# Transposing loads in eight pieces, and weight sums stored product by product

## The edit

The transposing load of a group is cut into eight loads of 128 rows, each issued ahead of the h store of one of the first eight pairs of the group before (group 0 keeps its two loads). They count on a semaphore of their own. GpSimd's sums of y move from pairs 4 to 8 to pairs 9 to 11, and its sums of the down weights from pairs 9 and 10 to 5 and 6. The stored weight sums are laid out product by product in DRAM, so a partition's row is 2 KB there instead of 8 KB (wa) and 6 KB (wb).

```diff
-    wa_h = nc.dram_tensor("wa_scr", [NP, 128, 4, 2, 512], BF16, kind="Internal")
-    wb_h = nc.dram_tensor("wb_scr", [NP, 128, 3, 2, 512], BF16, kind="Internal")
+    wa_h = nc.dram_tensor("wa_scr", [NP, 4, 128, 2, 512], BF16, kind="Internal")
+    wb_h = nc.dram_tensor("wb_scr", [NP, 3, 128, 2, 512], BF16, kind="Internal")
...
-                g.dma_start(wa_h.ap()[p, :, 1:4], wsum[:, 0:3]).then_inc(s_wst, 16)
-                g.dma_start(wb_h.ap()[p, :, 1:3], wsum[:, 3:5]).then_inc(s_wst, 16)
+                g.dma_start(wa_h.ap()[p, 1:4].transpose([1, 0, 2, 3]), wsum[:, 0:3]).then_inc(s_wst, 16)
+                g.dma_start(wb_h.ap()[p, 1:3].transpose([1, 0, 2, 3]), wsum[:, 3:5]).then_inc(s_wst, 16)
...
-                        elif 4 <= p <= 8:
-                            if p == 4:
+                        elif p == 5 or p == 6:
+                            for k in range(3) if p == 5 else range(3, 5):
+                                wd_sum(grp, k)
+                        elif p >= 9:
+                            if p == 9:
                                 g.wait_ge(s_m7, NP * grp)
-                                g.wait_ge(s_fm, 32 * (grp + 2))
-                            y_sum(p - 4, grp + 1)
-                        elif p == 9 or p == 10:
-                            for k in range(3) if p == 9 else range(3, 5):
-                                wd_sum(grp, k)
+                                g.wait_ge(s_fmt, 128 * (grp + 1))
+                            for k in ((0, 1), (2, 3), (4,))[p - 9]:
+                                y_sum(k, grp + 1)
...
+            def yraw_tile(g, k):
+
+                rows = slice(1024 * g + 128 * k, 1024 * g + 128 * k + 128)
+                q.dma_start_transpose(sets[g % 2][0][:, k // 4, :, 128 * (k % 4):128 * (k % 4) + 128],
+                                      y1b_h.ap()[rows, :]).then_inc(s_fmt, 16)
...
-                    for half in range(2):
-                        yraw_load(g + 1, half)
...
                 for p in range(NP):
+                    if p < 8 and g + 1 < NG:
+                        yraw_tile(g + 1, p)
                     h_store(NP * g + p)
...
-                t.wait_ge(s_fm, 32 * (g + 1))
+                if g == 0:
+                    t.wait_ge(s_fm, 32)
+                else:
+                    t.wait_ge(s_fmt, 128 * g)
...
-                a.dma_start(wa[:, i % 2], wa_h.ap()[i % NP]).then_inc(s_wa[i % 2], 16)
+                a.dma_start(wa[:, i % 2], wa_h.ap()[i % NP].transpose([1, 0, 2, 3])).then_inc(s_wa[i % 2], 16)
...
-                a.dma_start(wb[:, i % 2], wb_h.ap()[i % NP]).then_inc(s_wb[i % 2], 16)
+                a.dma_start(wb[:, i % 2], wb_h.ap()[i % NP].transpose([1, 0, 2, 3])).then_inc(s_wb[i % 2], 16)
```

More of the change, by code:

```diff
@@ L157, in build_program @@
     s_fm, s_st = sem("y1fm_in"), many("out_st", 4)
+    s_fmt = sem("y1fm_tile_in")
     s_hw, s_hr = many("h_out", 2), many("h_in", 4)
@@ L301, in sums_store @@
             def sums_store(p):
-                g.dma_start(wa_h.ap()[p, :, 0], raw[:, p % 2, 1, :, 1, :]).then_inc(s_wst, 16)
-                g.dma_start(wb_h.ap()[p, :, 0], raw[:, p % 2, 0, :, 0, :]).then_inc(s_wst, 16)
+                g.dma_start(wa_h.ap()[p, 0], raw[:, p % 2, 1, :, 1, :]).then_inc(s_wst, 16)
+                g.dma_start(wb_h.ap()[p, 0], raw[:, p % 2, 0, :, 0, :]).then_inc(s_wst, 16)
                 g.wait_ge(s_wsum, 5 * (p + 1))
-                g.dma_start(wa_h.ap()[p, :, 1:4], wsum[:, 0:3]).then_inc(s_wst, 16)
-                g.dma_start(wb_h.ap()[p, :, 1:3], wsum[:, 3:5]).then_inc(s_wst, 16)
+                g.dma_start(wa_h.ap()[p, 1:4].transpose([1, 0, 2, 3]), wsum[:, 0:3]).then_inc(s_wst, 16)
+                g.dma_start(wb_h.ap()[p, 1:3].transpose([1, 0, 2, 3]), wsum[:, 3:5]).then_inc(s_wst, 16)
             def y_sum(k, grp):
```

## The computation

```python
x = layernorm(x + attention(x))            # x: 16 x 4096 x 1024
gate = einsum('bsd,hd->bsh', x, w_gate/127)   # hidden size 3072
up   = einsum('bsd,hd->bsh', x, w_up/127)
h    = silu(gate) * up
x = layernorm(x + einsum('bsh,dh->bsd', h, w_down/127))
```

## The kernel as it stood

| | us |
|---|---|
| median of 3 runs | 2715.01 (2677.93 to 2827.58) |
| the profiled execution | 2720.72 |
| its span (slowest core, core 1) | 2719.1 |
| spans of the 8 cores | 2577.6 to 2719.1 |
| TensorE matmuls busy | 2424.2 (89%) |
| VectorE / GpSimd / ScalarE busy | 1547.7 / 1359.1 / 809.0 |

### Profiler output for the unedited kernel

The page is one execution under the profiler, slowest core; times in us unless marked ns, Lnnn a source line. Parts: engine busy times, 40 slices in busy tenths (PEclk is TensorE's granted clock), DMA queues, the critical chain, the costliest instruction groups (busy, mean ns, idle before and its releaser), DMA issues.

```text
span 2719.1 us, 41746 instructions; the slowest of 8 cores (2577.6 to 2719.1 us)
## 1 busy us (share of the span) xinstructions
PE 2424.2 (89%) x13952; PEld 1116.7 (41%) x13952; DVE 1547.7 (57%) x1990; ACT 809.0 (30%) x1002; POOL 1359.1 (50%) x1029
## 2 busy tenths in 40 slices
PE   6999999999599398598895995968999899999998
PEld 2454544454244143243342442423444344444443
DVE  1467777766376266275563763645666555555554
ACT  0344444444333133132231331322333111221121
POOL 1266766665243042152341431512354788888885
PEclk9999999999899699799897997988999899999999
DMA  9588887877957968969669598595576555555552
GB/s 164 132 226 214 214 220 216 241 215 225 175 178 179 117 196 157 145 190 187 165 197 142 196 164 157 198 148 159 196 244 182 216 192 193 213 216 191 193 213 93
DMA packets 213937, 507.12 MB, mean 187 GB/s; under 512 B 78688, under 2 KB 135008, under 8 KB 194016
## 3 DMA queue, kind: packets, MB, share of 16 engines
q1 hardware_dynamic: 149568, 219.74, 33.9%
q10 hardware_dynamic: 46080, 226.51, 26.8%
q0 software_dynamic: 18080, 58.20, 11.4%
HBM read 367.56 MB, written 156.24 MB: 193 GB/s over the span
## 4 chain that ended last, share of the span: by engine, by line
PE 76%; SPq 13%; DMA 5%; DVE 3%; issue 2%; POOL 1%; ACT 1%; ACTq 0%; DVEq 0%; POOLq 0%
PE unit L723 34%; PE unit L786 21%; SPq L487 13%; PE unit L610 8%; PE unit L680 7%; PE unit L623 4%; DMA h_scr<-hst 3%; PE unit L667 1%; DMA wqkv_bf<-wqkv 1%; PE unit L598 1%; PE unit L647 1%; DVE y L914 0%; DVE bst L919 0%; DVE cc L964 0%; DVE ca L978 0%
## 5 line engine op out<-in xcount | busy, mean ns | idle before, releaser
L723 PE MATMUL unit<-y_sums_b,wb 128*128 128x512 bf16 x2304 | 530.0, 387 | 196.2 <-DVE cc L964 141.8
L405 POOL TENSOR_TENSOR ca<-ca,cb 128x1024 f32<-128x1024 f32 x96 | 225.0, 2344 | 949.6 <-ACT cb L1143 949.5
L786 PE MATMUL unit<-wds,h_sums 128*128 128x512 bf16 x1920 | 429.4, 382 | 11.7 <-DVE h_sums L998 8.8
L723 PEld LDWEIGHTS unit<-y_sums_b,wb 128*128 128x128 bf16 x2304 | 228.1, 99 | 480.4 <-issue 218.5
L723 PE MATMUL unit<-y_sums_a,wa 128*128 128x512 bf16 x1536 | 370.7, 385 | 39.1 <-DMA wa<-wa_scr 36.1
L964 DVE TENSOR_TENSOR cc<-unit,ca 128x1024 f32<-128x1024 f32 x96 | 117.6, 1225 | 484.5 <-POOL ca L405 250.4
L723 PE MATMUL unit<-yraw,wa 128*128 128x512 bf16 x1536 | 366.1, 381 | 5.2 <-DVE y L914 5.2
L439 POOL TENSOR_TENSOR h_sums<-ht 128x1536 bf16<-128x1536 bf16 x96 | 299.4, 3120 | 58.4 <-PE unit L786 45.1
L786 PEld LDWEIGHTS unit<-wds,h_sums 128*128 128x128 bf16 x1920 | 188.8, 98 | 241.9 <-issue 18.4
L723 PEld LDWEIGHTS unit<-y_sums_a,wa 128*128 128x128 bf16 x1536 | 151.9, 99 | 229.3 <-issue 55.0
L1125 ACT ACTIVATE sg<-unit 128x512 bf16<-128x512 f32 x192 | 114.6, 597 | 392.4 <-PE unit L723 392.4
(11 more groups left out here) (87 smaller groups left out, 3031.7 us busy)
## 6 DMA issues: line engine op xcount, KB each, us to landing
wa<-wa_scr ACTq DMA_DIRECT2D x96, 1024.0 KB, 6.1
wb<-wb_scr ACTq DMA_DIRECT2D x96, 768.0 KB, 4.8
h_scr<-hst SPq DMA_DIRECT2D x96, 512.0 KB, 3.7
ht<-h_scr SPq DMA_DIRECT2D x32, 1536.0 KB, 7.3
xr<-x SPq DMA_DIRECT2D x64, 512.0 KB, 7.5
y_scr<-y ACTq DMA_DIRECT2D x64, 512.0 KB, 7.2
xrd<-y_scr SPq DMA_DIRECT2D x64, 512.0 KB, 8.6
out<-y1p SPq DMA_DIRECT2D x64, 512.0 KB, 4.4
```

The source lines that it names most:

```text
L405: g.tensor_tensor(ca[:, i % 2, :], ca[:, i % 2, :], cb[:, :], ALU.subtract).then_inc(s_t, 1)
L723: mm = t.matmul(bank[:, 512 * gu:512 * (gu + 1)], w[:, 128 * dc:128 * (dc + 1)], y_of(m, i // NP)[:, dc, :], start=begin and dc == 0, stop ...
L786: mm = t.matmul(bank[:, 512 * (q % 2):512 * (q % 2) + 512], a, wds[p][:, WD[m]], start=begin and p == 0, stop=p == NP - 1, skip_group_chec ...
```

## Measured

Change in run time: -8.6%.

The changed kernel was faster: 0.9136 of the time before, 95% interval 0.8866 to 0.9407, and on a second occasion, with more executions of both on one chip, 0.9142 (0.9122 to 0.9163), which is 232 us of 2699. Its executions took 2464.17 and 2463.03 us the first time and 2463.94 to 2467.73 us the second. Executions in which a die ran longer at a lower clock, or which lay over 1.5% above the fastest of the same kernel, are left out of every comparison here; with them the median of the first four is 2647.8 us. The profiled execution took 2464.17 us, and its cores lie close together: 2453.6 to 2462.5 us, where before they lay between 2577.6 and 2719.1.

The account below looks back on a forecast made before the run. The prediction took DMA load to bound gate and up after the change: 157 us a group instead of about 183, 25 us saved at seven group changes, 175 us in all, giving 2540 us, range 2450 to 2690.

Parts of the forecast that it names:

- 25 us at each of seven changes of group: Gate and up: a group should cost 157 us where it cost about 183, 25 us saved seven times, 175 us.
- The main cause: Sync queue at a group change: two transposing loads issue in 62.6 us, the next group's first h stores behind them.
- 252 us are lost at the changes of group: Gate and up: 1423 us against 1171 of undisturbed TensorE, so 252 us lost, some 36 at each of seven changes.
- The DMA is the limit afterwards, 157 us a group against 147 of TensorE: Gate and up after the change: DMA 88 us a quiet group plus 70 transposition, 158; group 147 to 165, 157 taken.
- the forecast's lower end: Gate and up: a group costs 147 us, TensorE's own time; the range of the whole time starts at 2450 us.
- The 70 us for the transposition: DMA load a group in gate and up: roughly 1.11 x 89 less 4 x 7.3 us, called an overestimate.
- A store takes 6.2 us to issue and a piece 7.8 us, 14 us of queue in a pair of 12.2: Sync queue, first eight pairs: 12.45/2 and 62.6/8 us, 14 at worst; the double buffer absorbs much of the slip.
- Four times the packets for the weight loads may delay them, within some 19 us of slack: Weight loads, rows of 2 KB instead of 8: wa's 6.1 us to landing may grow, within some 19 us slack.
- The way to a slower kernel, pieces that take 14 us each beside the weight loads: Gate and up: pairs take 20 us for eight of twelve, 63 us lost a group, about 2900 us; slower 0.13.

## Review

### Why the prediction was right, and where its sum was off

The time came out within the range of 2450 to 2690 us, near its lower end and below the likeliest time, 2540 us: 2464 us. The saving was forecast at 175 us (25 us at each of seven changes of group; the forecast's own figures, 183 us a group before and 157 after, give 26 and 182) and measured at 232 us against the kernel before on the same chip, and 253 us in the traced stage.

The main cause is the one forecast: the transposition of the next group stood as one block on the sync queue ahead of the stores of h. VectorE waited 234.2 us for those stores, in seven waits; TensorE waited 141.8 us for VectorE's first step of a pair and 90.5 us for weight loads, which landed in 28.4 us (wa) and 21.7 us (wb) in a stalled stretch, against 6.0 and 5.4 us in a quiet one. With the transposition spread, the wait for stores is gone and the gate and up stage takes 1170 us in place of 1423. That it is the spreading, and neither the form of the load nor the rows, was shown by running the parts. The table has the slowest core of each profiled execution (on up to three chips), and the median of its eight cores from the start of the first matmul on `yraw` to the start of the last one of the stage:

| kernel | gate and up, slowest core, us | first to last matmul, median core, us |
|---|---|---|
| before: two loads together, rows of 8 and 6 KB | 1423 | 1381 |
| two loads together, rows of 2 KB | 1332 | 1306 |
| eight pieces together, rows of 2 KB | 1286 | 1276 |
| two loads four pairs apart, rows of 2 KB | 1195 | 1164 |
| eight pieces, one a pair, rows of 8 and 6 KB | 1175 | 1170 |
| the change: eight pieces, one a pair, rows of 2 KB | 1170 | 1163 |

Shorter rows soften the block while it stands, and smaller loads may too (the row with eight pieces together also has GpSimd's sums moved, so that its part is not separated); once the block is spread, shorter rows are worth about 10 us. Not shown apart are the block's two effects, stores held behind it on the queue and weight loads slowed beside it: no run issues the block from another queue.

Point by point:

- *252 us are lost at the changes of group.* Right: 253 us came back on the slowest core, and TensorE stands still 5.4 us of the stage. 24 us of it are matmuls that ran faster: 1188.46 us of them became 1164.61, as the mean granted clock rose from 0.92 to 1.00.
- *The DMA is the limit afterwards, 157 us a group against 147 of TensorE.* This is the term that was mis-sized, and it made the forecast 76 us too high. A group took 146 us (1170/8), what TensorE needs; with the 147 us of the forecast's lower end the time would have been 2467 us. The 70 us for the transposition came from a DMA share of 1.11 in the stalled stretch. That share adds up the queues (71.0% for the sync queue, 35.8% for the scalar queue, 3.6% for GpSimd's), and at 1.11 the engines moved 136 GB/s, less than the 191 GB/s of a quiet stretch at 0.60: packets took longer in the jam, and the share overstates the work. The prediction warned that packets that wait count too, and used it all the same. After the change the share is 0.88 over the stage, 129 us of a group's 146 and not 157, with 212 GB/s in place of 174, and TensorE waited 2.2 us in all for wa.
- *A store takes 6.2 us to issue and a piece 7.8 us, 14 us of queue in a pair of 12.2.* Both wrong, though neither entered the sum. The 12.45 us were two stores and the gap between them, merged in one line; a store holds the queue 0.36 us. A piece holds it 2.1 us (median), not an eighth of 62.6, because most of the 62.6 went to the second load, which stood behind the first: the first held the queue 8.53 us, the second 54.00. With the two loads four pairs apart each held it 6.9 us (median).
- *Four times the packets for the weight loads may delay them, within some 19 us of slack.* Right: wa lands in 8.1 us in place of 6.1, wb in 5.7 in place of 4.8, and TensorE waits 2.2 us in all. With the pieces and the old rows wa took 7.0 us, so the packets are only a part of the growth.
- *The way to a slower kernel, pieces that take 14 us each beside the weight loads.* It did not come: the longest piece held the queue 8.4 us, pieces landed in 9.6 us (median), and no store was waited for.

### What to carry to other kernels

A large load that stands ahead of small stores on one queue costs what the buffers behind those stores can't cover; spread it between the stores before making it smaller or rearranging what competes with it. Two large loads four pairs apart, with the shorter rows, got 228 of the 253 us back on the slowest core, and on the median core as much as eight pieces (1164 us against 1163). How long a queue was busy with a transfer measured here what stood ahead of it (54.00 us as the second of two, 6.9 us alone), not the transfer: price it from one that found the queue free, and read the count at the end of a merged line before dividing its length.

### What was not expected of the hardware

- **A transposing load is slow beside other traffic, and its cost depends on what surrounds it.** 512 rows of 2 KB, 1 MB, landed in 42.3 us (median in the stage, slowest core) as one of two with weight rows of 8 and 6 KB beside them, in 24.0 with weight rows of 2 KB, and in 14.1 with no second one behind it, which is 74 GB/s from issue to landing (1.05 MB in 14.1 us). Over the cores these medians are 19 to 42, 18 to 24 and 11 to 15 us (eight cores, in the last case the seven with a record). The Trainium skill, "Advanced Engine Details and Errata", section "X-Bar Transpose (TRN2)", says that transposing transfers are as fast as plain ones; the trace disagrees, since a plain load of 1 MB (wa) landed in 6.1 us (median) in the run in which the transposing one took 14.1.
- **The granted clock fell while TensorE stood still and came back with work.** Windows of the kernel before in one stalled stretch (length in us; busy us and counts of TensorE, its weight loads, VectorE, ScalarE and GpSimd; granted clock; DMA share; GB/s):

```profile
1070.00:1080.00 10.00, 9.13 (x43) 3.93 (x41) 6.24 (x8) 2.87 (x5) 4.46 (x5) 1.00 1.35 59
1080.00:1090.00 10.00, 0.00 (x0) 0.00 (x0) 2.20 (x3) 0.63 (x1) 0.00 (x0) 0.68 1.30 118
1090.00:1100.00 10.00, 0.00 (x0) 0.00 (x0) 0.00 (x0) 0.00 (x0) 0.00 (x0) 0.50 1.20 110
1100.00:1130.00 30.00, 13.25 (x48) 5.25 (x48) 0.69 (x1) 3.76 (x5) 2.34 (x1) 0.67 1.25 143
1130.00:1135.00 5.00, 2.88 (x8) 1.05 (x9) 4.25 (x5) 0.00 (x0) 0.00 (x0) 0.51 0.21 74
1135.00:1140.00 5.00, 5.00 (x25) 2.29 (x24) 4.08 (x5) 3.15 (x4) 0.00 (x0) 1.00 0.19 41
```

  0.50 is the lower level, 1.2 GHz, and 1.00 the upper, 2.4 GHz; after the stall the first eight matmuls still ran near the lower one. The 56 matmuls between 1100 and 1135 us took 16.1 us, where the rate of the changed kernel (5380 in 1164.61 us) gives 12.1. Seven stalls of this size would make 28 us (an estimate); the stage's matmuls took 24 us longer than after the change.
- **The clock can also dip under steady work.** With the pieces and the old rows on one chip, the down stage ran at 0.94, a mean between the two levels, with TensorE busy throughout (599.23 us for 2616 matmuls); the changed kernel's profiles on two other occasions show 566 us for them. It is not the kernel: all four kernels profiled on that chip show it, the one with only the rows changed too, on two to eight of their cores (0.94 to 0.97 between 2060 and 2440 us), and the cores 0 and 1, 2 and 3, 4 and 5, 6 and 7 always with the same value. Why is open; a single time from one chip can hide 30 us of it.
